# A two-layer decoder on one core: row transfers issued by ScalarE, merged register queries, and a new order of work

## The chip, the cores and the metric

The kernel runs on one core of a Trainium2 chip. The metric is device time of one execution in microseconds; the median of the runs shown is 433.93 us (433.54 to 440.31, three runs). One further execution was taken with the profiler, and its trace is what the rows below come from.

## The reference

Two batches of 256 tokens with 128 channels pass six sublayers, each behind a layer norm and with a residual sum; two of them also read a context of 512 tokens with 96 channels per batch.

```
x = x + attn(ln(x))                       # A: 16 heads of 8, softmax over 256 keys
x = x + xattn(ln(x), ctx)                 # X: 8 heads of 64, softmax over 512 context keys
x = x + masked_attn(ln(x))                # F: 16 heads of 8, two classes of tokens, 5 register tokens
x = x + delta_rule(ln(x))                 # D: 16 heads of 8, recurrence over tokens
x = x + xattn(ln(x), ctx)                 # Y: 16 heads of 64
x = x + mlp(ln(x))                        # E: gelu, layer norm, ternary weights
```

In F a token's class is `pos = sim > 0.9`, where sim is its mean cosine to a given query, scaled to 0..1 by the minimum and maximum over all tokens of both batches; a token attends the register tokens and its own class, and a register token takes the mean of its attention to both classes. In D, `state = state * (1 - b*k*k') + b*v*k'` elementwise per token, and `out[i] = sum over j of state[i][j] * q[j]`.

## The kernel before, in words

Activations are kept transposed, channels on partitions and tokens along the row. Each attention is cut into units: four narrow units of four heads (A and F) or four and eight wide units of two heads (X and Y) per batch, 40 units in all, numbered 0 to 7 for A, 8 to 15 for X, 16 to 23 for F and 24 to 39 for Y. A narrow unit has its keys and queries (job `kq`), made in two fp16 halves from ScalarE's copy `hi` and VectorE's masking into `Kr` and `Qr`; a wide one has `k` and `q`, whose halves SP places into K1, K2 and Q12 by transfers within SBUF. For each unit TensorE computes scores with queries on partitions, VectorE reduces them to maxima (`max`, four half-tiles per unit), TensorE turns the maxima into a row (`turn`), ScalarE copies the row negated into `mrow`, and a transfer puts it into a spare row of the query operand. Then the scores with keys on partitions (`sc`) come out with the maximum subtracted, ScalarE takes the exponential into `Pr`, and TensorE multiplies by the values (`pv`) into ACC. Narrow units get their sums from a column of ones beside the values (`zt`); for wide ones GpSimd adds up the exponentials and TensorE sums over partitions (`den`), ScalarE takes logarithm and exponential of the sums and VectorE normalizes.

Between F and its scores stands the class: `cs` turns sim into a row, `classes` on VectorE finds minimum and maximum and the masks, and SP's `class_rows` writes them into rows of Kr and Qr. `rs`, `rt`, `rv` and `rz` are the register tokens' own attention. D has `dp` (projections), `dt`, then for each of eight steps `dj` (TensorE spreads keys and queries, VectorE multiplies, ScalarE adds one) and `ds` (VectorE scans along the tokens and multiplies by the queries, GpSimd adds up), and `do`, `dy`, `dw`. The last layer has `eh` (Gelu), `ev1` and `ev2` (layer norm), `et` (transposition), `eo`. `out` is an output projection.

The order of the work on every engine is written out in the table ORDERS: SP, GpSimd, TensorE, ScalarE and VectorE each go through their list, and an entry waits on semaphores for what it needs. Three PSUM banks, AUX, are handed out in TensorE's order to all jobs but scores and values. Scores have three banks (SC3) and exponentials three buffers (Pr). On ScalarE, an activation function whose table is not loaded gets a table load ahead of it; `preload_act_table_set(LN_EXP)` loads the set that has logarithm and exponential together.

## Time and profile before

| | |
|---|---|
| Median of the runs shown | 433.93 us |
| Profiled execution, time | 438.23 us |
| Profiled execution, span | 436.4 us |
| Mean granted clock of TensorE | 0.873 |
| TensorE busy | 344.8 us (79%) |
| VectorE busy | 316.4 us (73%) |
| ScalarE busy | 234.7 us (54%) |
| GpSimd busy | 135.3 us (31%) |
| Chain that ended last, by engine | TensorE 47%, VectorE 30%, ScalarE 7%, issue 6%, DMA 4%, SP's queue 4% |

The busy shares are means over phases that differ much, so the table alone does not say what bounds the kernel; the time of the profiled execution is that of its span and 1.8 us around it. A granted clock of 1.00 is 2.4 GHz and of 0.50 is 1.2 GHz; a mean between tells how long each was granted. The issuing of a DMA is not counted as busy time of an engine.

### The profile page before, as it was taken

What the parts mean: (1) busy time and instruction counts of PE and PEld (TensorE: products, weight loads), DVE (VectorE), ACT (ScalarE), POOL (GpSimd) and SP (SyncE); (2) the same over time, 40 slices, a digit from 0 to 9 for tenths busy, and PEclk for the clock granted to TensorE, in tenths of its full rate; (3) what the DMA queues carried; (4) which work ended last, traced back from release to release, by engine and by line L of the source; (5) the groups of instructions that cost most, each with busy time, mean ns of one, the idle gap of its engine ahead of it and who ended that gap; (6) DMA issues with size and microseconds to landing.
All of it is one profiled execution on the core that took longest, in us unless ns stands there. A gap on an engine that the chain in (4) does not pass through costs nothing.

```text
span 436.4 us, 7164 instructions
## 1 busy us (share of the span) xinstructions
PE 344.8 (79%) x2396; PEld 180.5 (41%) x2396; DVE 316.4 (73%) x723; ACT 234.7 (54%) x488; POOL 135.3 (31%) x124
## 2 busy tenths in 40 slices
PE   2799888979989915999885565898999999977833
PEld 1334433534645501344442342344454654433612
DVE  5757787677776664579889898858988777569444
ACT  3435767657546710737772333456766566887241
POOL 3696000426328000000012212264544443526200
PEclk9857999999999975889986555799999999998875
DMA  7910022022110000000013001112122122200000
GB/s 200 268 20 2 1 50 50 12 55 58 37 38 2 0 1 3 2 2 3 0 45 103 0 0 25 38 41 63 44 52 58 45 48 57 53 20 0 2 12 12
DMA packets 23923, 16.62 MB, mean 38 GB/s; under 512 B 4896, under 2 KB 22736, under 8 KB 23888
## 3 DMA queue, kind: packets, MB, share of 16 engines
q1 hardware_dynamic: 23888, 16.17, 15.0%
q8 instruction: 20, 0.33, 0.3%
q14 instruction: 15, 0.12, 0.1%
HBM read 6.36 MB, written 0.26 MB: 15 GB/s over the span
## 4 chain that ended last, share of the span: by engine, by line
PE 47%; DVE 30%; ACT 7%; issue 6%; DMA 4%; SPq 4%; POOL 1%; ACTq 0%; DVEq 0%; POOLq 0%
PE ACC L627 7%; DVE maxima L1170 4%; PE AUX L716 4%; PE AUX L706 4%; PE AUX L575 4%; PE SC L603 3%; PE AUX L577 3%; PE AUX L576 3%; PE SC L604 3%; PE ACC L619 3%; DVE maxima L1172 3%; PE AUX L744 3%; DMA Q<-Ql 3%; PE AUX L723 2%; PE SC L597 2%
## 5 line engine op out<-in xcount | busy, mean ns | idle before, releaser
L873 ACT ACTIVATE Pr<-SC 128x512 f32<-128x512 f32 x160 | 89.8, 591 | 28.5 <-PE SC L604 16.0
L1170 DVE TENSOR_REDUCE maxima<-AUX 128x1 f32<-128x512 f32 x96 | 62.8, 685 | 16.6 <-PE AUX L706 16.4
L545 POOL TENSOR_TENSOR Psum<-Pr 128x512 f32<-128x512 f32 x24 | 31.6, 1315 | 111.6 <-ACT Pr L873 111.3
L627 PE MATMUL ACC<-Pr,V 128*64 128x256 f32 x384 | 58.2, 409 | 4.9 <-DVE zn L1079 2.7
L1172 DVE TENSOR_REDUCE maxima<-AUX 128x2 f32<-128x512 f32 x64 | 41.6, 682 | 15.0 <-PE AUX L716 14.5
L603 PE MATMUL SC<-Q,K 128*128 128x256 f16 x192 | 46.4, 274 | 1.4 <-DMA Q<-mrow 1.3
L604 PE MATMUL SC<-Q,K 65*128 65x256 f16 x192 | 46.4, 273 | 0.0
L706 PE MATMUL AUX<-K,Q 128*128 128x512 f16 x96 | 36.4, 401 | 8.0 <-DMA Q<-Ql 5.3
L716 PE MATMUL AUX<-Kr,Qr 97*128 97x256 f16 (+1 forms) x128 | 28.5, 328 | 13.7 <-DMA Qr<-R 10.5
L547 POOL TENSOR_TENSOR Psum<-Psum,Pr 128x512 f32<-128x512 f32 x24 | 31.1, 1296 | 22.8 <-ACT Pr L873 22.0
L627 PEld LDWEIGHTS ACC<-Pr,V 128*64 128x64 f32 x384 | 22.7, 139 | 28.5 <-issue 16.8
L938 ACT ACTIVATE mrow<-AUX 2x256 f16<-2x256 f32 (+1 forms) x40 | 14.7, 367 | 32.7 <-PE AUX L723 32.5
L548 POOL TENSOR_TENSOR Psum<-Psum,Pr 128x512 f32<-128x512 f32 x24 | 31.1, 1297 | 1.9
L922 ACT ACTIVATE K<-AUX 128x1024 f16<-128x1024 f32 x24 | 24.6, 1025 | 9.0 <-PE AUX L577 8.7
L560 POOL TENSOR_TENSOR R<-R,lng 128x256 f32<-128x256 f32 x1 | 0.7, 725 | 82.0 <-issue 82.0
L603 PEld LDWEIGHTS SC<-Q,K 128*128 128x128 f16 x192 | 18.8, 98 | 14.1 <-issue 10.6
L597 PE MATMUL SC<-Qr,Kr 97*128 97x512 f16 (+1 forms) x64 | 24.2, 419 | 0.0
L716 PEld LDWEIGHTS AUX<-Kr,Qr 97*128 97x128 f16 (+1 forms) x128 | 11.6, 110 | 29.8 <-issue 15.8
L1163 DVE TENSOR_TENSOR Kl<-AUX,K 128x512 f16<-128x512 f32 x24 | 16.4, 685 | 8.9 <-ACT K L922 8.9
L619 PE MATMUL ACC<-Pr,V 128*32 128x256 f32 x256 | 21.1, 406 | 0.9 <-ACT Pr L873 0.9
L927 ACT ACTIVATE V<-AUX 128x512 f32<-128x512 f32 x24 | 14.0, 592 | 13.0 <-PE AUX L577 12.8
L604 PEld LDWEIGHTS SC<-Q,K 65*128 65x128 f16 x192 | 18.8, 98 | 5.1
(339 smaller groups left out, 715.9 us busy)
## 6 DMA issues: line engine op xcount, KB each, us to landing
K<-K SPq DMA_DIRECT2D x48, 64.0 KB, 2.0
K<-Kl SPq DMA_DIRECT2D x48, 64.0 KB, 2.0
Q<-Q SPq DMA_DIRECT2D x24, 64.0 KB, 2.1
Q<-Ql SPq DMA_DIRECT2D x48, 32.0 KB, 1.9
csth<-in_const_dram SPq DMA_DIRECT2D x1, 532.0 KB, 5.8
zn<-in_c_Wq_dram SPq DMA_DIRECT2D x1, 512.0 KB, 8.3
wo_Y<-in_c_Wo_dram SPq DMA_DIRECT2D x1, 512.0 KB, 9.0
R<-in_ctx_dram SPq DMA_DIRECT2D x1, 384.0 KB, 4.2
```

Source lines behind the costliest of these rows:

```text
L545: alone(nc.gpsimd.tensor_tensor(t, e[:, 0, :], e[:, 1, :], ALU.add), "sums_done")
L547: alone(nc.gpsimd.tensor_tensor(t, t, e[:, 0, :], ALU.add), "sums_done")
L597: last = mm(dst, Kr[0:n, b, u, k * P:(k + 1) * P], Qr[0:n, b, u % 3, 2 * half:2 * half + 2, :].rearrange("p j s -> p (j s)"), start=True, ...
L603: mm(dst[:, h * S:(h + 1) * S], K1[:, r, h, keys], Q12[:, r, h, :], start=True, stop=False)
L604: last = mm(dst[:, h * S:(h + 1) * S], K2[0:65, r, h, keys], Q12[0:65, r, 2 + h, :], start=False, stop=True)
L619: last = mm(ACC[32 * j:32 * j + 32, a % 2, 0:S], V8[:, 2 * b + k, 4 * u + j, :], Pr[:, c % 3, j * S:(j + 1) * S], start=(k == 0), stop=(k ...
L627: last = mm(ACC[64 * h:64 * h + 64, a % 2, 0:S], V[:, b * 4 + 2 * k + half, (2 * u + h) * 64:(2 * u + h + 1) * 64], Pr[:, c % 3, (2 * half ...
L706: last = mm(dst, Q12[:, r, e, rows], K1[:, r, e, :], start=True, stop=True)
L716: last = mm(dst[:, m * S:(m + 1) * S], Qr[0:n, b, u % 3, 2 * e + m, rows], Kr[0:n, b, u, :], start=True, stop=True)
L873: A(Pr[:, c % 3, half * 512:(half + 1) * 512], SC3[:, m % 3, :], ACT.Exp, scale=SCALE[p]).then_inc(sem("exp_done"), 1)
L1170: last = v.tensor_reduce(maxima[:, i % 2, t, m:m + 1], src, AX, ALU.max)
L1172: last = v.tensor_reduce(maxima[:, i % 2, t, 2 * m:2 * m + 2], src.rearrange("p (a s) -> p a s", a=2), AX, ALU.max)
```

## The change

The rows of the maxima are now transferred by ScalarE, whose job `turn` waits for its own copy and then issues the DMA; SP no longer has `turn` jobs. SP's late weight loads are jobs `ld` in its list, two groups of them behind the first key placements. The register queries of a batch are padded to 8 columns a head (NQX) and become one job of four matmuls side by side in place of four jobs. The class computation takes minimum and maximum per batch as each row arrives, compares against 0.9 of the range without scaling the row, and its rows go out on two queues (keys on SP, queries on ScalarE), with a semaphore per batch. In D the product of state and queries moves from VectorE to GpSimd, which reads the queries from a copy that ScalarE makes (Qs). The wide output projection sums with the head pair as the outer loop and waits only at the last two head pairs. Both Gelus of a batch are one job. All five lists of the order are new.

```
     ("sp", """
-        turn/0/0 turn/1/0 turn/2/0 turn/3/0 turn/4/0 turn/5/0 k/8/0 k/9/0 turn/6/0 q/8/0 turn/7/0 q/9/0 q/10/0 k/10/0 turn/8/0 turn/9/0
...
+        ld/0/0 ld/0/1 ld/0/2 k/8/0 ld/0/3 k/9/0 q/8/0 q/9/0 k/10/0 q/10/0 ld/0/4 k/11/0 q/11/0 k/12/0 q/12/0 q/13/0 k/13/0 k/14/0 q/14/0
...
+        Qs = sb("Qs", [P, 2, S])
...
-            def class_rows():
-
-                sp.wait_ge(sem("cls_done"), 1)
-                for c, row in ((0, POSROW), (1, NEGROW)):
-                    for b in range(B):
+            def class_keys():
+
+                sp.wait_ge(sem("cls_done"), 2)
+                for b in range(B):
+                    for c, row in ((0, POSROW), (1, NEGROW)):
                         sp.dma_start(Kr[row:row + 1, b, :, :], cls_k[:, c, b, :].unsqueeze(1).to_broadcast([1, 4, S]))\
-                            .then_inc(sem("class_rows"), 16)
-                        sp.dma_start(Qr[row:row + 1, b, :, :, :].rearrange("p u j s -> p (u j) s"),
-                                     cls_q[:, c, b, :].unsqueeze(1).to_broadcast([1, 12, S])).then_inc(sem("class_rows"), 16)
+                            .then_inc(sem(f"class_rows_k{b}"), 16)
...
-                elif kind == "ds" and j >= 1:
-
+                elif kind == "ds":
+
+                    pool.wait_ge(sem("d_state"), 8 * i + j + 1)
                     consumed(pool, "dj", i, j)
-                    before = room(i, 2) if j == 1 else room(i, 7)
-                    alone(nc.gpsimd.tensor_tensor(room(i, 7), before, room(i, 2 + j % 2), ALU.add), "d_sum")
+                    alone(nc.gpsimd.tensor_tensor(room(i, 2 if j else 7), room(i, j % 2), Qs[:, j % 2, :], ALU.mult), "d_term")
+                    if j:
+                        alone(nc.gpsimd.tensor_tensor(room(i, 7), room(i, 7), room(i, 2), ALU.add), "d_sum")
...
                         n = COUNT[p]
-                        pe.wait_ge(sem("norm_done"), AT[p, j, n - 1] + 1)
-                        for t in range(2):
-                            for u in range(n):
+                        for u in range(n):
+                            if u >= n - 2:
+                                pe.wait_ge(sem("norm_done"), AT[p, j, u] + 1)
+                            for t in range(2):
                                 last = mm(dst[:, t * P:(t + 1) * P], zn[:, u, j * S + t * P:j * S + (t + 1) * P], wo2[p][:, u, :],
-                                          start=(u == 0), stop=(u == n - 1))
+                                          start=(u == 0 and t == 0), stop=(u == n - 1 and t == 1))
...
+                    for u in range(4):
+                        last = mm(dst[32 * u:32 * u + 32, 0:S], Qx[0:ROWS, i, u, :, :].rearrange("p j r -> p (j r)"),
+                                  Kr[0:ROWS, i, u, :], start=True, stop=True, tile_position=(0, 32 * u))
...
+            def rows(a):
+
+                p, b, u = UNITS[a]
+                consumed(act, "turn", a, 0)
+                if a_wide(a):
+                    act.dma_start(Q12[64:65, w_at[a] % 3, 2:4, :], mrow[0:2, a % 2, :]).then_inc(sem(f"rows{a % 2}"), 16)
+                else:
+                    act.dma_start(Qr[MAXROW:MAXROW + 1, b, u % 3, :, :], mrow[0:4, a % 2, :])\
+                        .then_inc(sem(f"rows{a % 2}"), 16)
...
+                elif kind == "cl":
+                    act.wait_ge(sem("cls_done"), 3)
+                    for b in range(B):
+                        for c, row in ((0, POSROW), (1, NEGROW)):
+                            act.dma_start(Qr[row:row + 1, b, :, :, :].rearrange("p u j s -> p (u j) s"),
+                                          cls_q[:, c, b, :].unsqueeze(1).to_broadcast([1, 12, S])).then_inc(sem(f"class_rows_q{b}"), 16)
                 elif kind == "turn":
...
                     free(A(mrow[0:hu, i % 2, :], src[0:hu, 0:S], ACT.Identity, scale=-1.0), job)
+                    rows(i)
...
+                    if 8 * i + j >= 2:
+                        act.wait_ge(sem("d_term"), 8 * i + j - 1)
+                    free(A(Qs[:, j % 2, :], src[:, S:2 * S], ACT.Identity), job)
...
-                elif kind == "eh":
-                    act.wait_ge(sem("aux_ready"), n + 1)
-                    free(A(hidden(i, j), src, ACT.Gelu), job)
-                    if j == 1:
-                        nc.scalar.preload_act_table_set(LN_EXP)
+                elif kind == "eh" and j == 1:
+                    for t in range(2):
+                        one = ("eh", i, t)
+                        act.wait_ge(sem("aux_ready"), BANK[one] + 1)
+                        free(A(hidden(i, t), bank(one), ACT.Gelu), one)
+                    nc.scalar.preload_act_table_set(LN_EXP)
...
-                for n, op in enumerate((ALU.min, ALU.max)):
-                    last = v.tensor_reduce(ext[:, n:n + 1], simrow[:, :, REG:S], mybir.AxisListType.XY, op)
...
+                then(v.tensor_scalar(ext[:, 6:7], ext[:, 5:6], ext[:, 4:5], 0.9, ALU.subtract, ALU.mult))
+                pos = cls_q[:, 0, :, REG:S]
+                then(v.tensor_scalar(pos, simrow[:, :, REG:S], ext[:, 4:5], ext[:, 6:7], ALU.subtract, ALU.is_gt))
...
                 elif kind == "ds":
                     dve.wait_ge(sem("d_decay"), 8 * i + j + 1)
+                    if j >= 2:
+                        dve.wait_ge(sem("d_term"), 8 * i + j - 1)
                     at = room(i, 12, 2) if j % 2 == 0 else room(i, 8, 2)
-                    state = room(i, j % 2)
-                    then(v.tensor_tensor_scan(state, at[:, 0:S], at[:, S:2 * S], 0.0, ALU.mult, ALU.add))
-                    if j >= 2:
-                        dve.wait_ge(sem("d_sum"), 7 * i + max(1, j - 2))
-                    free(v.tensor_tensor(room(i, 2 + j % 2), state, bank(("dj", i, j))[:, S:2 * S], ALU.mult), ("dj", i, j))
+                    v.tensor_tensor_scan(room(i, j % 2), at[:, 0:S], at[:, S:2 * S], 0.0, ALU.mult, ALU.add).then_inc(sem("d_state"), 1)
```

The new lists move every engine's instructions. TensorE at the start, ahead of the first turn of maxima, before: L657 transposes the context, L716 are maxima, L662 transposes x, L575 to L577 project the context for X, and L723 is the turn.

```order
L657 MATMUL AUX<-cst,R 96x128 x4
L716 MATMUL AUX<-Kr,Qr 128x256 x2
L662 MATMUL AUX<-cst,xn 128x128 x2
L716 MATMUL AUX<-Kr,Qr 128x256 x2
L575 MATMUL AUX<-w_X,ctxh 128x512
L576 MATMUL AUX<-w_X,ctxh 128x512
L577 MATMUL AUX<-w_X,ctxl 128x512
L716 MATMUL AUX<-Kr,Qr 128x256 x6
L723 MATMUL AUX<-cst,maxima 4x128 x2
```

And the same place in the changed kernel, where L570 to L572 project A's values ahead of the turn and the third head group behind it, L712 are the maxima and L719 is the turn:

```order
L570 MATMUL AUX<-wv_A,xh 128x128
L571 MATMUL AUX<-wv_A,xh 128x128
L572 MATMUL AUX<-wv_A,xl 128x128
L712 MATMUL AUX<-Kr,Qr 128x256 x12
L719 MATMUL AUX<-cst,maxima 4x128 x2
L570 MATMUL AUX<-xh,wr_A 128x256
L571 MATMUL AUX<-xl,wr_A 128x256
```

The projections of the context and both second transpositions now stand behind the turn.

ScalarE around the Gelus of batch 0, before: L1012 is Gelu, L948 and L950 are logarithm and exponential of a unit's sums, L938 copies a row of maxima, L873 is the exponential of scores, L922 copies keys or queries.

```order
L1012 ACT_TABLE_LOAD
L1012 ACTIVATE R<-AUX 128x512
L922 ACTIVATE Q<-AUX 128x2x256
L948 ACT_TABLE_LOAD
L948 ACTIVATE Zs<-ACC 128x256
L950 ACT_TABLE_LOAD
L950 ACTIVATE Zs<-Zs 128x256
L938 ACTIVATE mrow<-AUX 2x256
L873 ACTIVATE Pr<-SC 128x512 x2
L948 ACT_TABLE_LOAD
L948 ACTIVATE Zs<-ACC 128x256
L950 ACT_TABLE_LOAD
```

In the changed kernel, with L1027 for Gelu, L866 for the exponential of scores, L947 for the copy of the row and L882 for its transfer:

```order
L866 ACTIVATE Pr<-SC 128x512
L1027 ACT_TABLE_LOAD
L1027 ACTIVATE R<-AUX 128x512 x2
L1028 ACT_TABLE_LOAD
L866 ACTIVATE Pr<-SC 128x512
L947 ACTIVATE mrow<-AUX 2x256
L882 DMA Q<-mrow 1x2x256
L866 ACTIVATE Pr<-SC 128x512 x2
```

Two Gelus stand between two loads, and the row's transfer is an entry of ScalarE's own.

GpSimd in the delta rule of batch 0, before: L560 are products with the norm's gain and bias, L566 the sums over the steps.

```order
L560 TENSOR_TENSOR R<-R,lng 128x256
L560 TENSOR_TENSOR R<-R,lnb 128x256
L566 TENSOR_TENSOR R<-R 128x256 x7
```

In the changed kernel L559 is the product of state and queries and L561 the sum:

```order
L559 TENSOR_TENSOR R<-R,Qs 128x256
L553 TENSOR_TENSOR R<-R,lng 128x256
L553 TENSOR_TENSOR R<-R,lnb 128x256
L559 TENSOR_TENSOR R<-R,Qs 128x256
L561 TENSOR_TENSOR R<-R 128x256
```

GpSimd has two instructions a step where it had one.

## Rows read from the trace of the kernel before

**Rows 1.** Busy time by stretch: engine busy (instructions), granted clock, DMA share, GB/s.

```profile
20.00:40.00 20.00, 18.56 (x91) 7.58 (x90) 11.59 (x20) 8.38 (x18) 18.90 (x23) 0.54 0.15 30
...
160.00:180.00 20.00, 11.19 (x44) 4.17 (x48) 9.59 (x25) 3.44 (x8) 0.00 (x0) 0.54 0.02 3
...
240.00:260.00 20.00, 11.57 (x58) 8.45 (x59) 16.95 (x55) 7.05 (x23) 3.83 (x5) 0.50 0.00 0
...
320.00:340.00 20.00, 18.75 (x131) 9.29 (x128) 16.20 (x27) 12.95 (x24) 11.47 (x9) 1.00 0.20 48
...
380.00:400.00 20.00, 16.21 (x107) 8.00 (x104) 14.65 (x28) 16.89 (x29) 6.60 (x5) 0.91 0.09 21
```

In each row the engines come in this order: TensorE's matmuls, its weight loads, VectorE, ScalarE, GpSimd.

**Rows 2.** Groups by line: busy us and mean ns, then idle before and its releasers.

```profile
L603 PE MATMUL SC<-Q,K 128*128 128x256 f16 x192 | 46.4, 274 | 1.4 <-DMA Q<-mrow 1.3
```

**Rows 3.** Timeline, 13 to 30 us: start, duration, engine, line, operation, count.

```profile
15.35 0.68 DVE L1172 TENSOR_REDUCE maxima<-AUX 128x2 f32<-128x512 f32 x1
...
24.52 0.59 PE L723 MATMUL AUX<-cst,maxima 128*4 128x128 f32 x2
...
29.60 0.63 PE L597 MATMUL SC<-Qr,Kr 97*128 97x512 f16 x1
```

**Rows 4.** Chain that ended last, 157 to 169 us: start, duration, what.

```profile
157.38 0.42 DVE R L1207
...
157.89 1.26 DVE ext L1084 x2
...
159.54 0.54 DVE R L1088
...
161.56 0.61 SPq L443
...
162.21 0.75 SPq L445
...
166.46 1.92 DMA Qr<-R
...
168.52 0.60 PE AUX L716 x2
```

**Rows 5.** Single lines, register queries: duration ns min/median/max, first and last start.

```profile
L1214 DVE TENSOR_REDUCE mreg<-AUX x8: 402/405/413, 172.7 to 213.7; 20x1 f32<-20x256 f32 x8
...
L969 ACT ACTIVATE Preg<-AUX,mreg x8: 449/465/467, 173.4 to 215.5; 20x256 f32<-20x256 f32 x8
```

**Rows 6.** Single lines, delta rule of batch 0: scan, product with queries, GpSimd's sum.

```profile
L1269 DVE TENSOR_TENSOR_SCAN R<-R x8: 678/682/899, 230.7 to 242.1; 128x256 f32<-128x256 f32 x8
...
L1272 DVE TENSOR_TENSOR R<-R,AUX x8: 420/420/421, 231.4 to 242.8; 128x256 f32<-128x256 f32 x8
...
L566 POOL TENSOR_TENSOR R<-R x7: 722/726/979, 233.0 to 243.4; 128x256 f32<-128x256 f32 x7
```

**Rows 7.** Timeline, delta rule of batch 0: its first product and its last transposition.

```profile
229.13 0.69 DVE L1263 TENSOR_TENSOR R<-AUX,R 128x512 f32<-128x512 f32 x1
...
244.25 0.66 PE L807 MATMUL AUX<-cst,R 128*128 128x128 f32 x2 [0.79 <-POOL R L566]
```

**Rows 8.** Timeline of ScalarE, first and last of seven table loads, and the first Gelu.

```profile
378.38 1.28 ACT L1012 ACT_TABLE_LOAD   x1
379.68 0.60 ACT L1012 ACTIVATE R<-AUX 128x512 f32<-128x512 f32 x1
...
393.19 1.28 ACT L1014 ACT_TABLE_LOAD   x1
```

**Rows 9.** Chain that ended last: the wide output projections of batch 1.

```profile
144.85 1.79 PE AUX L744 x16
...
412.01 3.82 PE AUX L744 x32
```

**Rows 10.** Single lines: SP's issues of the rows of maxima, narrow and wide units.

```profile
L416 SPq DMA_DIRECT2D Qr<-mrow x16: 572/573/739, 25.5 to 214.8; - x16
...
L414 SPq DMA_DIRECT2D Q<-mrow x24: 597/630/663, 76.5 to 396.2; - x24
```

More of the change, by code:

```diff
@@ L34 @@
 R_SEL, R_BLK, R_QX = 0, 8 * P, 8 * P + 4 * S
-NCH = R_QX + 16 * REG
+NQX = 8
+NCH = R_QX + 16 * NQX
 def constants():
@@ new lines @@
+        pv/18/10 rv/0/0 zt/17/0 sc/19/01 max/21/0 max/21/1 sc/19/10 pv/18/11 turn/20/0 max/21/2 pv/19/00 sc/19/11 rz/0/0 max/21/3
+        kq/22/0 zt/18/0 pv/19/01 pv/19/10 turn/21/0 sc/20/00 pv/19/11 max/22/0 max/22/1 max/22/2 sc/20/01 max/22/3 zt/19/0 sc/20/10
+        pv/20/00 sc/20/11 kq/23/0 pv/20/01 zT/2/0 sc/21/00 pv/20/10 sc/21/01 pv/20/11 pv/21/00 turn/22/0 max/23/0 sc/21/10 rs/1/0
+        out/2/0 sc/21/11 pv/21/01 max/23/1 max/23/2 pv/21/10 pv/21/11 max/23/3 sc/22/00 sc/22/01 zt/20/0 xT/3/0 sc/22/10 rt/1/0
@@ new lines @@
+        max/32/0 max/32/1 pv/30/11 max/32/2 max/32/3 sc/31/00 tg/0/0 den/30/0 sc/31/01 sc/31/10 turn/32/0 sc/31/11 max/33/0 max/33/1
+        q/34/0 pv/31/00 pv/31/01 pv/31/10 max/33/2 sc/32/00 sc/32/01 k/34/0 max/33/3 sc/32/10 sc/32/11 pv/31/11 pv/32/00 pv/32/01
+        den/31/0 turn/33/0 q/35/0 k/35/0 out/4/0 pv/32/10 max/34/0 max/34/1 sc/33/00 max/34/2 sc/33/01 max/34/3 sc/33/10 sc/33/11
+        turn/34/0 pv/32/11 pv/33/00 k/36/0 q/36/0 max/35/0 pv/33/01 pv/33/10 den/32/0 pv/33/11 max/35/1 sc/34/00 max/35/2 sc/34/01
@@ L148 @@
+        turn/38/0 pv/37/00 pv/37/01 max/39/0 max/39/1 max/39/2 pv/37/10 max/39/3 sc/38/00 sc/38/01 turn/39/0 sc/38/10 sc/38/11 pv/37/11
+        den/37/0 pv/38/00 pv/38/01 tt/1/0 sc/39/00 sc/39/01 sc/39/10 et/0/0 pv/38/10 sc/39/11 pv/38/11 et/0/1 pv/39/00 pv/39/01 pv/39/10
+        den/38/0 pv/39/11 den/39/0 out/4/1 eo/0/0 xT/5/1 eh/1/0 eh/1/1 et/1/0 et/1/1 eo/1/0
     """),
     ("act", """
-        ln1/0/0 xT/0/0 split/0/0 cT/0/0 ln1/0/1 kq/0/0 kq/1/0 split/1/0 kq/2/0 v/X0/0 v/X0/1 cT/1/0 xT/0/1 v/X0/2 turn/0/0 v/X0/3
@@ L466, in _, with later @@
-            load(wdo[:], g["d_Wo"], "wo_in")
-            for p, n in (("X", "c0_bo"), ("F", "m_bo"), ("Y", "c1_bo")):
-                load(bias_out[p][:], bcast(g[n]), "vec_in")
-            load(qg[:], bcast(g["m_g"][0, 0, :]), "vec_in")
-            load(lng[:], bcast(g["d_lng"]), "vec_in")
-            load(lnb[:], bcast(g["d_lnb"]), "vec_in")
-            for b in range(B):
-                load(Qx[:, b].rearrange("p u j r -> p (u j r)"), ch[:, R_QX:R_QX + 16 * REG], "qx_in")
+            def later(group):
+                if group == 0:
+                    load(raw["m_Wqkv"], g["m_Wqkv"], "wm_in")
+                elif group == 1:
+                    for n in ("d_Wk", "d_Wq", "d_Wv", "d_Wg", "d_Wbeta"):
+                        load(raw[n], g[n], "wd_in")
+                elif group == 2:
+                    for n in ("c1_Wv", "c1_Wk", "c1_Wq"):
+                        load(raw[n], g[n], "wy_in")
+                elif group == 3:
+                    load(wo8["A"][:], g["a_Wo"], "wo_in")
+                    load(wo8["F"][:], g["m_Wo"], "wo_in")
+                    load(wo2["X"][:], g["c0_Wo"].rearrange("(u p) n -> p u n", p=P), "wo_in")
+                    load(wo2["Y"][:], g["c1_Wo"].rearrange("(u p) n -> p u n", p=P), "wo_in")
+                    load(wdo[:], g["d_Wo"], "wo_in")
+                else:
+                    for p, n in (("X", "c0_bo"), ("F", "m_bo"), ("Y", "c1_bo")):
+                        load(bias_out[p][:], bcast(g[n]), "vec_in")
+                    load(qg[:], bcast(g["m_g"][0, 0, :]), "vec_in")
+                    load(lng[:], bcast(g["d_lng"]), "vec_in")
+                    load(lnb[:], bcast(g["d_lnb"]), "vec_in")
+                    for b in range(B):
+                        load(Qx[:, b].rearrange("p u j r -> p (u j r)"), ch[:, R_QX:R_QX + 16 * NQX], "qx_in")
@@ L478, in _ @@
                     sp.wait_ge(sem("k2_set"), 1)
-                if kind == "turn":
-                    rows(i)
-                elif kind == "k":
+                if kind == "k":
                     place_keys(i)
@@ L484, in _ @@
                     place_queries(i)
+                elif kind == "ld":
+                    later(j)
                 elif kind == "cl":
-                    class_rows()
+                    class_keys()
                 elif job == ("tg1", 0, 0):
```

305 lines of the change are left out of this document (136 added, 169 removed).

## The prediction

> **What bounds the kernel now.** I read the stretches of 20 us first [rows 1]. In the wide attention phases, such as 320 to 340 us, TensorE is busy 18.75 of 20 us at a granted clock of 1.00, with ScalarE at 12.95 and VectorE at 16.20: nothing but less TensorE work would shorten those. The slack is in four other places. From 20 to 40 us the clock is 0.54 and VectorE does 11.59 us. From 160 to 180 us TensorE is busy 11.19 us at 0.54: a chain of small steps for the class rows holds everything. From 240 to 260 us TensorE does 11.57 us while VectorE does 16.95: the delta rule. From 380 to 400 us ScalarE does 16.89, the most it does anywhere. I then read each place as a timeline or as a chain of waits, to see which wait ends last there. The rows of the maxima, whose transfers give the change its name, are not such a wait: in the whole span TensorE's score matmuls of line 603 wait 1.3 us for them [rows 2]. So I expect nothing from a faster transfer of a row, and look at what else is moved.
>
> **The change part by part.**
>
> *Start.* The first scores begin at 29.60 us [rows 3]. Before them TensorE turns the first maxima at 24.52, and ahead of that turn its order has three context projections, the second transposition of the context and of x, the third head group and three half-tiles of unit 1's maxima, none of which unit 0 needs. The first reduction of maxima starts at 15.35 and takes 0.68 us [rows 3]. In the new order the first turn stands behind the four half-tiles of unit 0's maxima and two of unit 1's: four reductions back to back would end at 15.35 + 4 x 0.68 = 18.1, so the turn, and the scores behind it, can come up to 6.4 us earlier. ScalarE's split of the weights now also stands ahead of the copy of x and no longer behind it, which may add half a microsecond. The work put off must still be done. VectorE's part of it is at least four reductions, 2.7 us, and VectorE has 8.4 us free in 20 to 40 us. I take 4.5 us of gain, with ends 0 (all of it is paid back) and 7. The late weights are now loaded by SP behind the first key placement. Their issues cost SP only; they are needed by the first output projection, some 20 us behind the first scores, and I cost them at nothing.
>
> *Class rows.* From the copy of the row of similarities at 157.38 to the first maxima at 168.52 are 11.1 us [rows 4]: 4.2 on VectorE, then eight issues on SP (0.61 and 0.75 for the first two, 4.9 in all), then 1.92 of landing. In the new form two reductions of half the length (I take 0.4 each, just under the copy of as many elements, 0.42) stand for two that take 1.26 together; the scaling of the whole row, 0.54, falls away [rows 4], and so do the reciprocal beside it and the memsets behind it, for which I take 0.2: 4.2 - 0.46 - 0.54 - 0.2 = 3.0. Then the two queues issue side by side, and batch 0 waits for two issues of each: 2 x 0.75 + 1.92 + 0.14. That is 6.6 us, 4.5 less. Against it, the masking of head group 18 on VectorE has gone from ahead of this chain into its middle; it was in VectorE's way before too, so I book 0.5 for it, a guess. Gain 4, ends 2.5 and 5.5.
>
> *Merged register queries.* Eight reductions of 0.405 us become two, and eight exponentials of 0.465 become two [rows 5]: 6 x 0.405 = 2.4 us of VectorE and 6 x 0.465 = 2.8 us of ScalarE. Both lie beside TensorE, so I take 1 us, ends 0 and 3.
>
> *Delta rule.* Each of the eight steps per batch costs VectorE a product of 0.69 [rows 7], a scan of 0.68 and a product of 0.42 [rows 6]; with that VectorE fills the stretch from the first product at 229.13 to the transposition at 244.25, 15.1 us [rows 7]. The last product of each step goes to GpSimd, with a copy of the queries out of PSUM on ScalarE (which does 7.05 of 20 us there [rows 1]). VectorE saves 8 x 0.42 = 3.4 us per batch. GpSimd now has two operations a step, 2 x 0.726 = 1.45, each followed by a wait for itself; its operation rises to 0.979 and the scan to 0.899 where they run together [rows 6]. So GpSimd needs 8 x (1.45 to 2.0) = 11.6 to 16 us, against the 11.0 to 12.7 us that VectorE's two instructions a step take and the 15.1 of now; and it ends one operation of 0.726 later than a product of 0.42 did. Batch 0: gain 0 to 3.4, at worst a loss of 2. Batch 1 runs under the beginning of the next attention, where VectorE is as full. For both I take 2 us, ends a loss of 4 and a gain of 6.7. The Trainium skill speaks against this part: GPSIMD Engine Reference, section "Performance versus the Vector engine", keeps elementwise work on VectorE and measures a two-input operation 1.96 times as long on GpSimd. The row has 0.726 against 0.420, 1.73 times, so the trace agrees in kind; whether it costs time depends on who is the fuller, which is the second rival.
>
> *Activation tables.* Between 378.38 and 393.19 us, both included, ScalarE loads tables seven times, 1.28 us each [rows 8]: it alternates between Gelu and the logarithms and exponentials of two units. The new order runs both Gelus of the batch together, with one load ahead and one behind: five loads, 6.4 us, are gone, at the place where ScalarE is fullest [rows 1] and the chain of waits runs through these loads. Behind it TensorE and VectorE are late next, so I take 4.5, ends 2 and 6.4. The Trainium skill, ScalarE: Activation LUTs, section "What ACT_TABLE_LOAD costs", puts a switch at 2.66 us, load and drain together; five would then be 13.3. The load at 378.38 ends at 379.66 and the Gelu starts at 379.68 [rows 8], so the drain is not seen and the row's 1.28 stands.
>
> *Wide output projection.* The last one takes 3.82 us behind the last normalized head pair, from 412.01 [rows 9], and lies on the path to the end; the other of batch 1, at 144.85, takes 1.79. With the sum over head pairs outermost, and a wait only at the last two, 14 of its 16 products of the last projection can be done before. What stays is 2 of 16, 0.5 us: gain 3.3; at 144.85 I take 0.7. The FFN output of batch 0 now stands behind it, under the normalization that follows. Together 4, ends 3.3 and 4.5.
>
> *Transfers issued by ScalarE.* On SP an issue takes 0.573 us for a narrow unit and 0.630 for a wide one [rows 10]. On ScalarE it stands behind its own copy and ahead of the next exponential: 16 x 0.573 + 24 x 0.630 + 4 x 0.75 = 27.3 us of ScalarE's time, in a kernel where it is busy 12 to 13 of 20 us in the wide phases [rows 1]. No row shows an issue on ScalarE. Ends: a gain of 1.3 (the wait of rows 2 goes, and issue lies beside the engine's work), a loss of 12 (every second issue delays an exponential that TensorE waits for). The 40 units in 436 us make 1.8 in 20 us, so ScalarE goes from 12.95 to about 14 of 20 in a wide phase, still under TensorE: nearer the lower end, I take a loss of 3.
>
> Sum: -4.5 - 4 - 1 - 2 - 4.5 - 4 + 3 = -17. The profiled execution took 438.2 us (span 436.4), 4.3 above the median of the runs shown, 433.9. From its own time that gives 421.2; from the median, 416.9, and the median is what is timed. **417 us.**
>
> **The rivals.**
>
> *All of it lands.* The start keeps its 7 us, the delta rule gives 5, the tables 6.4, and the issues on ScalarE cost nothing: -7 - 4.5 - 2 - 5 - 6.4 - 4 = -28.9, 405 us. For it speaks how far from full the engines are in these stretches; against it, that in an order fixed by hand an early engine often just waits for the next one. 15%.
>
> *GpSimd becomes the bound of the delta rule.* It decides from about 1.9 us a step, that is, if most of its operations take the 0.979 of a clash. Then both batches lose 2 us each, the first wide attention starts late, and if the start also pays back nearly all: -1 - 4 - 1 + 4 - 3.5 - 4 + 3 = -6.5, 427 us. 20%.
>
> *Slower: issues on ScalarE pace the exponentials.* One mechanism: an issue holds ScalarE's queue for 0.6 us, the next exponential comes that much later, and TensorE, which has three buffers of scores, stops. It decides from the point at which ScalarE with the issues, 12.95 + 1.8 x 0.63 in 20 us, passes TensorE's 18.75 [rows 1]; by these rows it doesn't on the mean, but if every unit's scores wait behind one issue, all 27.3 us land on the path, with the rest of the sum at -20: +7, 441 us. 5%.
>
> *The transfer is hidden anyway.* As said, the row's own way is; by the Trainium skill, DMA: Bandwidth & Descriptors, section "Issuing engines are not separate DMA queues", a second issuing engine saves only issue time. Only the class rows have issue time on the path here. This is part of the forecast.
>
> **How the numbers follow.** The forecast's own case, 408 to 424, has 60%. Two per cent, about what a measurement of this kernel tells from no change, is 425.3 to 442.6. Faster: 60 + 15 + a quarter of the 20 = 80%; within: 15%; slower: 5%. The sum of all good ends is -34, of all bad ends +8. The range of 404 to 429 leaves out part of the first rival, and of the others what lies above.
>
> **What would show it.** First scores near 20 to 24 us and not 29.6. About 7 us and not 11.1 from the copy of similarities to the first maxima of the third phase. The delta rule of batch 0 in 12 to 14 us, with the gaps of GpSimd shorter than VectorE's; were GpSimd without gaps there, the second rival holds. Two table loads in place of seven, and ScalarE under 15 us in that stretch. About 0.5 us from the last normalized head pair to the end of the last projection. In the wide phases a granted clock of 1.00 and TensorE above 18 of 20 us; if it falls under 17 with exponentials as releasers, the issues on ScalarE cost more than 3. The prediction is wrong if the phases between, which I left at their length, grow by what the four places gain.

## The result, and the profile after

| | before | changed |
|---|---|---|
| Median | 437.12 us (four runs, 433.54 to 442.62) | 415.23 us (four runs, 414.26 to 416.27) |
| Profiled execution, span | 436.4 us | 412.4 us |
| Mean granted clock | 0.873 | 0.909 |
| TensorE, VectorE, ScalarE, GpSimd busy | 344.8, 316.4, 234.7, 135.3 us | 333.9, 307.4, 232.1, 147.5 us |

The ratio is 0.957, with an interval of 0.952 to 0.962. Some executions run long whatever the kernel, so the table has all runs, but the ratio, and every median and difference below, leaves out those more than 1.5% above the fastest of their kernel, here 440.31 and 442.62 us of the kernel before. That gives 433.7 before and 415.2 changed, 18.5 us less. The forecast of 417 us is met, its sign and its size too. Its terms are another matter: some of them were far off, in both directions, and the sum hid it. A median of few runs has its own scatter: the changed kernel alone ran between 412.1 and 416.4 us in ten runs, variants of it over as much as 6 us. So below I read nothing into a difference under 2 us, and little into one under 3.

Windows of the changed kernel, columns as in [rows 1]: engine busy (instructions) of TensorE, its weight loads, VectorE, ScalarE, GpSimd; granted clock, DMA share, GB/s.

```profile
20.00:40.00 20.00, 17.95 (x134) 8.50 (x134) 16.86 (x33) 14.96 (x31) 19.06 (x23) 1.00 0.07 15
40.00:60.00 20.00, 15.97 (x118) 7.54 (x117) 13.29 (x34) 10.93 (x26) 1.14 (x1) 0.91 0.24 63
60.00:80.00 20.00, 14.98 (x94) 6.16 (x93) 11.15 (x26) 9.71 (x21) 0.00 (x0) 0.87 0.27 56
...
320.00:340.00 20.00, 18.85 (x142) 12.36 (x143) 12.60 (x29) 11.33 (x21) 10.06 (x8) 1.00 0.20 44
360.00:380.00 20.00, 16.19 (x116) 9.05 (x115) 16.78 (x28) 14.58 (x27) 12.25 (x10) 1.00 0.10 22
```

The wide phase of 320 to 340 us looks as it did: TensorE near 19 of 20 us at a clock of 1.00. The stretch of the Gelus, now 360 to 380 us, has 14.58 us of ScalarE, under the 15 that I named; TensorE does 16.19 there. From 20 to 40 us VectorE now does 16.86 us where it did 11.59, and the granted clock is 1.00 where it was 0.54 [rows 1]. But from 40 to 80 us TensorE falls to 16 and 15 us, and the clock with it: a hole that the forecast did not have.

Where the time came from is read from when certain instructions begin or end. Single lines of the changed kernel: duration in ns (least, median, most), first and last start, forms. L592 are narrow scores, L741 the wide projections, L1286 the scans, L800 the transposition behind the rule.

```profile
L592 PE MATMUL SC<-Qr,Kr x64: 375/380/635, 20.1 to 213.6; 97*128 97x512 f16 x32, 99*128 99x512 f16 x32
L741 PE MATMUL AUX<-wo_Y,zn x64: 273/275/378, 329.2 to 391.6; 128*128 128x128 f32 x64
L741 PE MATMUL AUX<-wo_X,zn x32: 274/275/378, 118.5 to 145.6; 128*128 128x128 f32 x32
L1286 DVE TENSOR_TENSOR_SCAN R<-R x8: 658/830/1177, 217.6 to 231.6; 128x256 f32<-128x256 f32 x8
L800 PE MATMUL AUX<-cst,R x2: 421/421/421, 235.3 to 235.5; 128*128 128x128 f32 x2
```

And of the kernel before, the lines that answer to them where the rows ahead of the prediction have none:

```profile
L597 PE MATMUL SC<-Qr,Kr x64: 376/381/634, 29.6 to 220.0; 97*128 97x512 f16 x32, 99*128 99x512 f16 x32
L744 PE MATMUL AUX<-wo_Y,zn x64: 275/275/347, 344.9 to 415.5; 128*128 128x128 f32 x64
L744 PE MATMUL AUX<-wo_X,zn x32: 273/275/347, 114.3 to 146.4; 128*128 128x128 f32 x32
```

| Mark (start, us) | before | changed | ahead by |
|---|---|---|---|
| First narrow scores | 29.6 | 20.1 | 9.5 |
| Last projection of X | 146.4 | 145.6 | 0.8 |
| First maxima of F | 168.5 [rows 4] | 162.8 | 5.7 |
| Last narrow scores of F | 220.0 | 213.6 | 6.4 |
| End of the delta rule, batch 0 | 244.2 [rows 7] | 235.3 | 8.9 |
| First projection of Y, batch 0 | 344.9 | 329.2 | 15.7 |
| Last projection of Y, batch 1 | 415.5 | 391.6 | 23.9 |

The start won 9.5 us, more than the 7 of my good end, and by the last projection of X, 125 us later, 8.7 of them were gone. From there to the first maxima of F, the stretch of the class rows, 4.9 were won, foretold as 4. From the last scores of F to the first projection of Y, 9.3 us were won where I had 2. From there to the last projection it is 8.2, about the 4.5 and 4 of tables and projection. Behind it both kernels take 21 us.

**The hole at 40 to 80 us.** Timeline of the changed kernel: start, duration, engine, line, operation, and in brackets the idle time before and what ended it.

```profile
38.70 0.59 SPq L402 DMA_DIRECT2D wo_A<-in_a_Wo_dram  x1
...
40.30 0.51 SPq L402 DMA_DIRECT2D wo_Y<-in_c_Wo_dram  x1
...
42.28 0.37 ACT L947 ACTIVATE mrow<-AUX 4x256 f16<-4x256 f32 x1
42.69 0.61 ACTq L884 DMA_DIRECT2D Qr<-mrow  x1
43.39 0.38 ACT L953 ACTIVATE Zs<-ACC 128x256 f32<-128x256 f32 x1 [0.74 <-ACT mrow L947]
...
47.41 0.59 PE L592 MATMUL SC<-Qr,Kr 97*128 97x512 f16 x1 [3.08 <-DMA Qr<-mrow]
```

SP issues the output weights (960 KB in all) at 38.70 to 41.4 us; the row of unit 4, 2 KB, goes out at 42.69, while they are still landing (by the profile's list the 512 KB of wo_Y take 4.4 us, wdo 5.8). The chain of waits gives its transfer 4.59 us, that of unit 8, among the biases, 4.01:

```profile
42.69 4.59 DMA Qr<-mrow
...
74.46 4.01 DMA Q<-mrow
```

TensorE stood for 3.08 us, and then it ran at the lower clock. Windows:

```profile
44.00:47.40 3.40, 0.34 (x3) 0.07 (x3) 1.68 (x3) 0.27 (x1) 0.00 (x0) 1.00 0.45 104
47.40:51.00 3.60, 3.59 (x20) 1.97 (x21) 1.12 (x3) 0.76 (x2) 0.00 (x0) 0.53 0.02 5
```

0.34 of 3.40 us busy, and behind it 20 matmuls at a clock of 0.53, the level of 1.2 GHz.

The brackets of the line at 43.39 show the other thing that no row of before could: what an issue costs on ScalarE. For the rows of the maxima it is 0.57 to 0.62 us itself (1.19 for the first), and the engine's next instruction stands 0.64 to 0.74 us behind the copy.

### The profile page after: what moved, and what is told of

It is laid out like the page before. It is cut to its first block, busy times and chain, and to the rows that moved or that the text cites. A ratio compares the mean times of both kernels' runs of the same rounds, so it can differ in the third digit from the quotient of the medians.

```text
span 412.4 us, 7152 instructions
## 1 busy us (share of the span) xinstructions
PE 333.9 (81%) x2384; PEld 180.4 (44%) x2384; DVE 307.4 (75%) x697; ACT 232.1 (56%) x493; POOL 147.5 (36%) x140
## 4 chain that ended last, share of the span: by engine, by line
PE 42%; DVE 32%; ACT 7%; issue 6%; DMA 6%; SPq 4%; ACTq 1%; POOL 0%; DVEq 0%; POOLq 0%
PE ACC L622 6%; DVE maxima L1176 6%; PE AUX L712 4%; PE AUX L701 4%; PE AUX L570 3%; PE SC L598 3%; PE AUX L572 3%; PE AUX L571 3%; PE SC L599 3%; DVE maxima L1178 2%; DMA Q<-Ql 2%; SPq L414 2%; PE AUX L719 2%; PE ACC L614 2%; DVE zn L1093 2%
## 5 line engine op out<-in xcount | busy, mean ns | idle before, releaser
L866 ACT ACTIVATE Pr<-SC 128x512 f32<-128x512 f32 x160 | 90.9, 596 | 46.7 <-PE SC L599 28.3
L622 PE MATMUL ACC<-Pr,V 128*64 128x256 f32 x384 | 55.2, 397 | 1.0 <-DVE zn L1093 0.7
L598 PE MATMUL SC<-Q,K 128*128 128x256 f16 x192 | 48.0, 281 | 1.7 <-DMA Q<-mrow 1.7
L599 PE MATMUL SC<-Q,K 65*128 65x256 f16 x192 | 48.1, 281 | 0.0
L701 PE MATMUL AUX<-K,Q 128*128 128x512 f16 x96 | 35.3, 403 | 9.7 <-DMA Q<-Ql 3.6
L559 POOL TENSOR_TENSOR R<-R,Qs 128x256 f32<-128x256 f32 x8 | 6.3, 794 | 79.5 <-DVE R L1286 77.8
L622 PEld LDWEIGHTS ACC<-Pr,V 128*64 128x64 f32 x384 | 23.1, 137 | 21.6 <-issue 11.6
L712 PE MATMUL AUX<-Kr,Qr 97*128 97x256 f16 (+1 forms) x128 | 26.9, 322 | 4.5 <-DMA Qr<-R 1.7
L947 ACT ACTIVATE mrow<-AUX 2x256 f16<-2x256 f32 (+1 forms) x40 | 14.7, 367 | 22.2 <-PE AUX L719 22.2
L592 PE MATMUL SC<-Qr,Kr 97*128 97x512 f16 (+1 forms) x64 | 23.4, 405 | 3.5 <-DMA Qr<-mrow 3.4
L657 PE MATMUL AUX<-cst,xn 128*128 128x128 f32 x24 | 5.6, 322 | 18.1 <-DVE xn L1133 17.6
```

The costliest lines, as they stand in the source:

```text
L598: mm(dst[:, h * S:(h + 1) * S], K1[:, r, h, keys], Q12[:, r, h, :], start=True, stop=False)
L599: last = mm(dst[:, h * S:(h + 1) * S], K2[0:65, r, h, keys], Q12[0:65, r, 2 + h, :], start=False, stop=True)
L622: last = mm(ACC[64 * h:64 * h + 64, a % 2, 0:S], V[:, b * 4 + 2 * k + half, (2 * u + h) * 64:(2 * u + h + 1) * 64], Pr[:, c % 3, (2 * half ...
L701: last = mm(dst, Q12[:, r, e, rows], K1[:, r, e, :], start=True, stop=True)
L712: last = mm(dst[:, m * S:(m + 1) * S], Qr[0:n, b, u % 3, 2 * e + m, rows], Kr[0:n, b, u, :], start=True, stop=True)
L866: A(Pr[:, c % 3, half * 512:(half + 1) * 512], SC3[:, m % 3, :], ACT.Exp, scale=SCALE[p]).then_inc(sem("exp_done"), 1)
```

## The experiments

All were compared with the kernel before, of which the medians were 436.5 to 437.6 us in these comparisons. The interval is that of the ratio to it.

**The changed kernel once more.** No edit.

> The changed kernel once more, unchanged, to have it beside the others with as many runs: 415 us, and a spread that tells which of the differences of 1 to 3 us can be read. If its median is above 416.5 us, the 1.6 us of the rows on SP and the 0.7 us of the class rows on SP are nothing.

414.45 us (412.08 to 416.37), ratio 0.948 (0.944 to 0.953). Differences below are against this number. Its profile has waits of 2.7 us for rows from 20 to 90 us, not 5.1, and the last projection of X at 142.0 us, not 145.6: how hard the loads hit differs from one execution to the next.

**Late loads.**

```
-        ld/0/0 ld/0/1 ld/0/2 k/8/0 ld/0/3 k/9/0 q/8/0 q/9/0 k/10/0 q/10/0 ld/0/4 k/11/0
+        ld/0/0 ld/0/1 ld/0/2 ld/0/3 ld/0/4 k/8/0 k/9/0 q/8/0 q/9/0 k/10/0 q/10/0 k/11/0
...
                 elif group == 3:
+                    sp.wait_ge(sem("rows0"), 32)
```

> The changed kernel, but the last two groups of weight loads are issued as soon as the row of unit 2 has landed (about 31 us), in place of behind the first key placement (38.70 us) and behind the queries of unit 10 (72.28 us). Theory, the late loads give the start's gain back: the rows of units 3 and 8 took 4.59 and 4.01 us to land beside these loads and TensorE waited 3.1 and 1.7 us for them; both landings go back to about 2 us, the waits go, the clock stays at 1.00 from 40 to 80 us, and the time falls to 408 to 411 us. Rival, the phase is bound by TensorE and VectorE anyway: the waits turn into others and the time stays at 414 to 416 us.

(The rows of 4.59 and 4.01 us are those of units 4 and 8.) 412.43 us, ratio 0.945 (0.939 to 0.951): 2 us, where the theory has 3.5 to 6.5 and the rival none, at the limit of what can be read. The trace says why; timeline of this kernel:

```profile
34.36 0.43 SPq L402 DMA_DIRECT2D bias_X<-in_c_bo_dram  x1
...
38.05 0.59 ACTq L885 DMA_DIRECT2D Qr<-mrow  x1
...
44.73 0.81 PE L593 MATMUL SC<-Qr,Kr 97*128 97x512 f16 x3 [4.00 <-DMA Qr<-mrow]
```

Both groups in one go take longer than the gap between two rows, and now the row of unit 3 lands behind them. In this kernel's chain of waits:

```profile
38.05 6.54 DMA Qr<-mrow
```

The collision moved to another row. So a second version separates the groups, and puts the largest weight, that of the last projection, into the later one.

**Late loads in two gaps, and one instruction at the end.**

```
+        ld/0/0 ld/0/1 ld/0/2 ld/0/3 k/8/0 k/9/0 q/8/0 q/9/0 k/10/0 q/10/0 ld/0/4 k/11/0
...
                 elif group == 3:
+                    sp.wait_ge(sem("rows0"), 32)
...
                 else:
+                    sp.wait_ge(sem("rows1"), 16 * 5)
+                    load(wo2["Y"][:], ..., "woy_in")
...
-        den/38/0 et/0/1 den/39/0 out/4/1
+        den/38/0 den/39/0 et/0/1 out/4/1
```

> The changed kernel with four of the five output weights loaded behind the row of unit 2 (about 31 us), the weights of the last projection and the biases behind the row of unit 9 (about 80 us), each group with no row in flight beside it, and VectorE's subtraction for the second half of batch 0's FFN moved behind the last normalized head pair. Theory, the late loads cost what the rows wait for beside them: no wait of TensorE over 1 us for a row between 20 and 90 us, the first wide scores near 74 us and not 78.6, and 0.7 us at the end: 406 to 409 us. Rival, it is no more than with the loads behind unit 2 alone, since other engines are next: 411 to 413 us.

407.15 us (404.91 to 409.16), ratio 0.932 (0.927 to 0.937): 7.3 us faster than the changed kernel, 30 faster than before. Waits of TensorE for DMAs, 20 to 90 us, in us in total, times, longest:

```profile
PE AUX L703 <- DMA Q<-Ql: 2.3, 2, 1.7
...
PE SC L594 <- DMA Qr<-mrow: 0.3, 1, 0.3
```

In the changed kernel it was 5.1 us for rows and 1.4 for queries. Windows of 40 to 60 us, to be held against those above:

```profile
40.00:60.00 20.00, 18.92 (x158) 8.77 (x158) 15.92 (x40) 13.89 (x33) 0.89 (x1) 1.00 0.10 22
```

158 matmuls in place of 118. The last projection of X starts at 137.6 us, 8.8 ahead of before, so nearly all of the start's gain is kept. The key placements on SP still stand beside a row there, issued at 42.44 us, and cost no such wait, so it was the late loads that took the gain. What the one instruction at the end gave was not measured apart: against the profile of the changed kernel run once more, 4.4 us are won by the last projection of X and 6.0 at the end.

**Rows of the maxima: SP in place of ScalarE.** ScalarE's job ends with its copy, SP's list gets 40 entries `turn`, each where it falls in order of time.

```
-                    rows(i)
...
+                if kind == "turn":
+                    rows(i)
```

> The changed kernel, but SP issues the rows of the maxima again, each at the place in SP's list that it has in order of time. Theory of the prediction (the issues on ScalarE cost 3 us of the path): 412 us. Rival 1, ScalarE's copy and issue hold nothing up: 415 us, no difference. Rival 2, the row then stands behind SP's four key placements (0.6 us each) and lands later: 417 to 420 us.

416.73 us, ratio 0.955 (0.949 to 0.961): 2.3 us slower, at the edge of what can be read. The waits have changed places. With the rows on SP, TensorE waits longer for them (9.2 us in all, 5.1 in the changed kernel):

```profile
PE SC L613 <- DMA Q<-mrow: 4.9, 4, 3.3
...
PE SC L607 <- DMA Qr<-mrow: 4.3, 4, 1.4
```

and in the changed kernel exponentials wait behind the issues:

```profile
ACT Pr L866 <- ACT mrow L947: 6.0, 9, 0.7
```

**Rows of the maxima on ScalarE, alone, in the kernel before.** SP's entries `turn` go, ScalarE's copy is followed by `rows(i)`.

> The kernel before, with nothing changed but that ScalarE issues the transfers of the rows behind its own copy. Theory of the prediction: ScalarE's queue is held 0.7 us per row, of which little is on the path: 3 us slower than before. Rival 1: the shorter way of the row gains what the issue costs, no difference. Rival 2: the exponentials come later throughout, 7 us slower or more.

444.35 us, ratio 1.017 (1.010 to 1.024): 7.1 us slower than the 437.28 of its comparison. The interval lies above 1, though the loss is under 2%. By itself, the part of the change that the title names first is a loss.

**The new code in the old lists.** And the same with the rows on SP again.

```
     ("pe", """
-        xT/0/0 cT/0/0 kq/0/0 kq/1/0 v8/0/0 max/0/0 max/0/1 max/0/2 max/0/3 max/1/0 max/1/1 turn/0/0
+        xT/0/0 cT/0/0 kq/0/0 kq/1/0 kq/2/0 max/0/0 max/0/1 v/X0/0 v/X0/1 cT/1/0 max/0/2 xT/0/1
...
```

> The code of the changed kernel with the five lists of the kernel before (the four jobs of a batch's register queries become one at the place of the last, all weight loads stand first on SP, both Gelus of a batch stand together at the place of the first). It tells what the new lists are worth. Theory 1, the prediction's terms without the start's 4.5 us: 421 to 424 us. Theory 2, most of the gain comes from the lists, because in the old ones a faster step only waits for the next: 428 to 433 us. Theory 3, the lists are worth nothing but the start, which is given back: 415 to 418 us.

> The code of the changed kernel with the lists of the kernel before, and SP issues the rows of the maxima as before: what is left of the change are the class rows, the merged register queries, the product on GpSimd, the Gelus together and the order of sums in the projection. Theory 1, the prediction's terms for these five (4, 1, 2, 4.5 and 4 us) add up in the old lists too: 421 to 424 us. Theory 2, they add up, but for the delta rule, which needs the new lists: 424 to 427 us. Theory 3, in the old lists the step behind just waits: 430 to 433 us, as with ScalarE's issues.

432.66 us, ratio 0.990 (0.982 to 0.997), and 427.90 us, ratio 0.980 (0.974 to 0.986). So the lists are worth 18.2 us, the issues on ScalarE cost 4.8 in the old lists (7 by the run before this), and the five other edits together gain 9.7, where my terms for them are 15.5. In the old lists GpSimd becomes the bound of the delta rule, my second rival. Timeline of GpSimd with the new code in the old lists, rows on SP, in the middle of batch 0's rule:

```profile
230.79 0.99 POOL L574 TENSOR_TENSOR R<-R,Qs 128x256 f32<-128x256 f32 x1
231.86 0.73 POOL L576 TENSOR_TENSOR R<-R 128x256 f32<-128x256 f32 x1
232.67 0.99 POOL L574 TENSOR_TENSOR R<-R,Qs 128x256 f32<-128x256 f32 x1
```

No brackets: 1.88 us a step without a gap over 0.1. From the last narrow scores to the end of the rule it is 25.5 us (212.6 to 238.1), and 24.2 before. No run has the old lists with the product on VectorE.

**The product back on VectorE.** And a control with only the entries moved that this needs.

```
-                    alone(nc.gpsimd.tensor_tensor(room(i, 2 if j else 7), room(i, j % 2), Qs[:, j % 2, :], ALU.mult), "d_term")
...
+                    free(v.tensor_tensor(room(i, 2 + j % 2), state, bank(("dj", i, j))[:, S:2 * S], ALU.mult), ("dj", i, j))
```

> The changed kernel, but in the delta rule VectorE multiplies the state by the queries, as before, and GpSimd only adds; four of VectorE's steps of batch 1 move up by a few entries so that no bank is held. VectorE gets 16 products of 0.42 us = 6.7 us back, between 217 and 286 us. Theory of the prediction (the move gave 2 us): 417 us. Theory 2, the move of the product made the 10 us that the phase gained: 420 to 425 us. Theory 3, the new lists made them and VectorE has room: 415 us.

> The changed kernel with the product on GpSimd, but with the four entries of VectorE's list moved up as in the run with the product on VectorE (scans 3, 4, 5 and 6 of batch 1 ahead of reductions of maxima). It tells what of that run's 10 us is the product and what the moved entries. If the entries cost nothing, 414 to 416 us, and the whole is the product's; if the maxima that now stand behind the scans are what TensorE waits for, 418 us or more.

424.45 us, ratio 0.972 (0.967 to 0.977), and 416.00 us, ratio 0.949 (0.942 to 0.956). The product's place is worth 8.5 us in the new lists, four times my 2; in the old lists the stretch with it was no shorter. The changed kernel's timeline of this stretch has VectorE's first product, and GpSimd's first operation and its two gaps.

```profile
214.70 0.69 DVE L1279 TENSOR_TENSOR R<-AUX,R 128x512 f32<-128x512 f32 x1
...
218.41 0.73 POOL L559 TENSOR_TENSOR R<-R,Qs 128x256 f32<-128x256 f32 x1 [77.84 <-DVE R L1286]
...
226.80 0.77 POOL L559 TENSOR_TENSOR R<-R,Qs 128x256 f32<-128x256 f32 x1 [0.68 <-POOL R L561]
...
229.06 0.97 POOL L559 TENSOR_TENSOR R<-R,Qs 128x256 f32<-128x256 f32 x1 [0.68 <-POOL R L561]
```

GpSimd is nearly as full as in the old lists, and the rule is no shorter: from 214.70 to the transposition at 235.3 it takes 20.6 us, against 15.1 before [rows 7]. But it starts 1.1 us behind the last narrow scores (213.6), where it was 9.1 (220.0 to 229.13), and VectorE works off norms and halves of keys for the next sublayers between its steps. The early start belongs to the lists and not to the product: with the product on VectorE the rule starts 1.5 us behind the last scores (214.2 to 215.7). From its first product to its last scan it then takes 22.0 us, against 16.9 in the changed kernel and 17.1 in the control. But that trace is of an execution of 433.42 us, 9 above its median, so how the 8.5 us come about is not shown.

The rule of the Trainium skill that I set against this part (GPSIMD Engine Reference, section "Performance versus the Vector engine": elementwise work stays on VectorE) has its price borne out in kind: 0.728 us on GpSimd in this kernel against 0.420 [rows 6], 1.73 times. What follows from it does not hold in these lists: with the product on VectorE the kernel is 8.5 us slower.

**The Gelus apart.** One exponential of scores and an inversion of sums come between them, and the tables change with each.

```
-        sc/37/00 eh/0/1 sc/37/01 turn/38/0 sc/37/10 sc/37/11 den/36/0
+        sc/37/00 eh/0/0 sc/37/01 den/36/0 eh/0/1 turn/38/0 sc/37/10 sc/37/11
```

> The changed kernel, but the two Gelus of batch 0 stand apart, with two exponentials of scores and one inversion of sums between them: six table loads between 364 and 375 us in place of two, 4 x 1.28 = 5.1 us more of ScalarE. Theory of the prediction (a load is on the path to nine tenths): 419 to 420 us. Rival, ScalarE has slack there since the other engines are later in the new lists: 416 us.

417.33 us, ratio 0.956 (0.949 to 0.962): 2.9 us for four loads of 1.28. Timeline of ScalarE in this kernel, first and last of six loads:

```profile
366.21 1.28 ACT L1027 ACT_TABLE_LOAD   x1
367.51 0.60 ACT L1027 ACTIVATE R<-AUX 128x512 f32<-128x512 f32 x1
368.12 1.28 ACT L866 ACT_TABLE_LOAD   x1
...
375.36 1.28 ACT L1029 ACT_TABLE_LOAD   x1
```

Of 5.1 us of loads, 2.9 reached the end, at a scatter that makes this a rough number.

**The projection waits for all.**

```
-                        for u in range(n):
-                            if u >= n - 2:
-                                pe.wait_ge(sem("norm_done"), AT[p, j, u] + 1)
-                            for t in range(2):
+                        pe.wait_ge(sem("norm_done"), AT[p, j, n - 1] + 1)
+                        for t in range(2):
+                            for u in range(n):
```

> The changed kernel, but the wide output projection waits for the last head pair and sums token tile by token tile, as before. Theory of the prediction: 28 of the 32 products of the last projection, 3.2 us, fall behind the last normalization, and a little of it at the other three places: 418 to 419 us. Rival, TensorE came to this projection only at 387.8 us, 3.4 us ahead of the last normalized pair, and the 3.2 us are merely in another order: 415 to 416 us.

420.44 us, ratio 0.963 (0.956 to 0.969): 6.0 us, more than the theory's 3.5 to 4.5. TensorE in this kernel at three of the four projections:

```profile
142.70 2.67 PE L740 MATMUL AUX<-wo_X,zn 128*128 128x128 f32 x16 [1.86 <-DVE zn L1092]
...
329.19 3.81 PE L740 MATMUL AUX<-wo_Y,zn 128*128 128x128 f32 x32 [2.54 <-DVE zn L1092]
...
389.84 5.34 PE L740 MATMUL AUX<-wo_Y,zn 128*128 128x128 f32 x32 [3.20 <-DVE zn L1092]
```

and the last projection in the changed kernel, with the end of the last normalized pair behind it:

```profile
387.83 4.09 PE L741 MATMUL AUX<-wo_Y,zn 128*128 128x128 f32 x32
...
390.72 0.43 DVE L1093 SCALAR_TENSOR_TENSOR zn<-Zs,zn 128x256 f32<-128x256 f32 x1
```

There the 32 products end 0.77 us behind the pair (391.92 against 391.15). Here they end 5.5 behind it (395.18 against 389.68), partly because TensorE, idle before, ran at a lower clock; window of this kernel:

```profile
389.80:395.20 5.40, 5.36 (x36) 5.38 (x37) 0.00 (x0) 0.00 (x0) 0.00 (x0) 0.70 0.02 3
```

With the waits of 1.86 and 2.54 us at two other places that makes 9.1 us, of which 6.0 reach the end.

**The class queries on SP.** All eight rows go out on SP, batch by batch.

```
+                    for c, row in ((0, POSROW), (1, NEGROW)):
+                        sp.dma_start(Qr[row:row + 1, b, ...], ...).then_inc(sem(f"class_rows_q{b}"), 16)
```

> The changed kernel, but SP issues all eight class rows, batch by batch. The first maxima of the third phase then wait for four issues of 0.73 us in place of two. Theory: 1.5 us later there, and at the end, 416.7 us. Rival, ScalarE's four issues of 3.06 us together hold up its copies behind them as much: 415 us.

414.08 us, ratio 0.949 (0.943 to 0.955): within the scatter of the changed kernel. In its trace the first maxima stand 7.1 us behind the copy of the similarities (158.28 to 165.37), against 6.2, so the second queue is worth 0.9 us there and not 1.5; whether that reaches the end stays open.

## Why the forecast was right, and which of its steps were not

*Start.* First scores at 20.1 us, in the range of 20 to 24 that I gave, but 9.5 us are more than the 6.4 that I derived. The first turn of maxima came 7.4 us earlier (line below, against 24.52 [rows 3]), and from it to the scores it is 2.9 us, before 5.1. There TensorE has another order and the clock of 1.00 in place of 0.50, for which I had no term; what each gave was not measured apart.

```profile
17.14 0.58 PE L719 MATMUL AUX<-cst,maxima 128*4 128x128 f32 x2
```

Wrong in "I cost them at nothing" for the late weights. I had looked for who needs them, and not for what else is on the DMA queues when they come. By the end of X 8.7 of the 9.5 us were gone in the trace compared here, so the term of 4.5 measured 0.8 there, and 4.4 in the repeat (142.0); with the loads moved it measures 8.8. That the term fits the repeat is luck: two errors cancel there. The sign that I named last for being wrong, a phase between that grows by what is gained, did come in this one phase. The Trainium skill has the rule (DMA: Bandwidth & Descriptors, section "Issuing engines are not separate DMA queues"): transfers run on the same 16 DMA engines and interleave, whichever engine starts them. The trace agrees: a row issued by ScalarE took 4.59 us beside SP's loads. I had used only the half of it that speaks of issue time.

*Class rows.* Right: from the copy of the similarities to the first maxima 6.2 us, forecast 6.6. Timeline of the changed kernel:

```profile
156.53 0.40 DVE L1218 COPY R<-AUX 1x256 f32<-1x256 f32 x1
156.87 0.40 DVE L1219 TENSOR_REDUCE ext<-AUX 1x1 f32<-1x251 f32 x1
...
159.39 2.92 SPq L431 DMA_DIRECT2D Kr<-R  x4
159.87 3.06 ACTq L940 DMA_DIRECT2D Qr<-R  x4
...
162.77 2.58 PE L712 MATMUL AUX<-Kr,Qr 99*128 99x256 f16 x10 [1.74 <-DMA Qr<-R]
```

The reduction of half a row takes the 0.40 us that I took, and the two queues issue side by side. In the old lists with rows on SP the same code takes 6.5 us.

*Register queries.* From the first maxima of F to its last scores 50.8 us, before 51.5: 0.7, forecast 1. No run undoes it. With the class rows it makes 5.6 us from the last projection of X to the last scores of F (68.0, before 73.6), and 5.7 in the old lists with rows on SP (67.9), where I had 5.

*Delta rule.* The term that was mis-sized most: 2 us forecast, 8.5 measured with the rest in place. The picture behind it was wrong too. I expected a rule of 12 to 14 us and got one of 20.6; I wrote that GpSimd without gaps would mean the second rival, and it had only two. The rival's price did not come: from the last narrow scores to the end of the rule it is 21.7 us, before 24.2, as the new lists begin the rule 8.0 us sooner and it is 5.5 longer. I had counted its length and not when it can begin. That explains the stretch, not the 8.5 us, since with the product on VectorE the rule begins as soon; their cause stays open. In the old lists, where it begins 7.8 us behind the scores (212.6 to 220.4), the rival's sign holds: 25.5 against 24.2.

*Tables.* Two loads in place of seven, as forecast; timeline of ScalarE in the changed kernel:

```profile
364.15 1.28 ACT L1027 ACT_TABLE_LOAD   x1
365.45 1.08 ACT L1027 ACTIVATE R<-AUX 128x512 f32<-128x512 f32 x2
366.55 1.28 ACT L1028 ACT_TABLE_LOAD   x1
```

The four that were put back cost 2.9 us, so five are worth 3.6 in proportion, where I took 4.5: inside the ends, as far as the scatter lets me say.

*Projection.* Mechanism right; at 6.0 us, it is half as much again as the 4 of the sum and above its upper end of 4.5. I had priced two of the four places, and none of the clock that TensorE loses in the wait.

*Transfers issued by ScalarE.* A loss of 3 us was forecast. In the old lists it is 5 to 7; in the new ones, none, rather a gain of 2. I had priced an issue as a cost of the engine alone. That cost is much the same in either list: exponentials wait behind the issues for 6.7 us in the old lists, in ten waits of up to 0.7, and for 6.0 in nine in the new ones. What differs is the other side: with the rows on SP, TensorE waits 9.2 us for them in the new lists and 2.0 in the old ones (1.7 and 0.3). How much of these waits reaches the end was not measured apart.

*Sum.* -17 forecast; -18.5 in the first comparison, -23.1 in the larger one (437.58 to 414.45). That 417 was met is in part luck: I subtracted from 433.9, the median of three runs, and the 436.5 to 437.6 of the later comparisons would have given about 420, 5 us too slow. The parts were added as if each edit had a worth of its own. By the runs the code in the old lists is worth 4.6 us, the lists with it 18.2. The slower rival's sign occurred, in the kernel before with this one edit. Its size did not: the rival put all 27.3 us of issues on the path, less 20 of gains, and the edit alone, without those gains, cost 7.

## What to carry to other kernels

Price a moved load not only by who needs it but by who is on the queues meanwhile: a transfer of 2 KB that a matmul waits for belongs in a gap of the large ones, and setting two groups of loads into such gaps gave 7 us more. An edit and an order of work are priced together: the same issue on ScalarE costs 5 to 7 us in one list and nothing that can be read in another, and the same product on GpSimd is worth 8.5 us in one, while in the other its stretch is 1.3 us longer. For a serial phase, ask when it can begin as well as how long it is: here it began 8.0 us sooner and took 5.5 longer.
